# Expert sum behind the selection, maxima turned two slots earlier, counts in another order

## The diff under test

Three pieces of order change; no instruction is added or taken away.

1. The sum of the first expert half (`residual`, r = 24) goes on DVE from `stage`, ahead of the selection, to `late`, behind it, in the same slot 13.
2. The maxima of the head group g are turned and copied in slot 4g + 2 (`max_group`), not in slot 4g + 4, where the group's first transposed scores need them; so in slots 2, 6, 10 and 14, not 0, 4, 8 and 12. `ring_marks` follows.
3. `counts_in` gives in each slot the first count of head n + 3, then the third of head n + 2, then (after the norms) the second of head n + 3; before, the third came ahead of the first. POOL's `correct` follows the same order.

```diff
--- before.py
+++ after.py
@@ -431,6 +431,11 @@
     return H <= n < HEADS and n % 2 == 1
 
 
+def max_group(n):
+
+    return n // G if n % G == G // 2 and 0 <= n < HEADS else None
+
+
 def ring_marks(own, older):
 
 
@@ -438,9 +443,9 @@
     q_middle, q_last = {2: 1}, {0: 1, 3: 4}
     count, marks = 0, {}
     for n in slots(own, older):
-        if own and n % G == 0 and 0 <= n - G < HEADS:
+        if own and max_group(n) is not None:
             count += 1
-            marks["max", n // G - 1] = count
+            marks["max", max_group(n)] = count
         if own and second_of_pair(n - PV_LAG):
             count += 1
         if own and 0 <= n - LAG < HEADS:
@@ -529,7 +534,7 @@
 
         def counts_in(n, half):
 
-            return [(head, j) for head, j in ((n + 2, 2) if half == 0 else (None, 2), (n + 3, half))
+            return [(head, j) for head, j in ((n + 3, half), (n + 2, 2) if half == 0 else (None, 2))
                     if head is not None and H <= head < HEADS]
 
         count_order = [c for n in range(-S_AHEAD, HEADS) for half in range(2) for c in counts_in(n, half)]
@@ -665,12 +670,12 @@
 
                     max_items = [0]
 
-                    def turn_max(n):
-
-                        pe.wait_ge(s["neg_ready"], n // G)
+                    def turn_max(g):
+
+                        pe.wait_ge(s["neg_ready"], g + 1)
                         ps = bank()
                         for a in range(G):
-                            last = nc.tensor.matmul(ps[MAX_ROW:MAX_ROW + 2, a * P:(a + 1) * P], k["neg_max"][:, (n // G - 1) % 2, a, :],
+                            last = nc.tensor.matmul(ps[MAX_ROW:MAX_ROW + 2, a * P:(a + 1) * P], k["neg_max"][:, g % 2, a, :],
                                                     identb[:, :], start=True, stop=True)
                         last.then_inc(s["filled"], 1)
                         max_items[0] = items[0]
@@ -850,8 +855,8 @@
                             gates[0] = items[0]
 
                     for n in slots(own, older):
-                        if own and n % G == 0 and 0 <= n - G < HEADS:
-                            turn_max(n)
+                        if own and max_group(n) is not None:
+                            turn_max(max_group(n))
                         if own and second_of_pair(n - PV_LAG - 1):
                             fold(n - PV_LAG - 1)
                         if own and 0 <= n - PV_LAG < H:
@@ -989,9 +994,9 @@
                             copy(unsentT[:, :], ps)
 
                     for n in slots(own, older):
-                        if own and n % G == 0 and 0 <= n - G < HEADS:
-                            h0 = n % H - G if n % H else H - G
-                            copy(qT[MAX_ROW:MAX_ROW + 2, (n - G) // H % 2, h0:h0 + G, :],
+                        if own and max_group(n) is not None:
+                            h0 = n % H // G * G
+                            copy(qT[MAX_ROW:MAX_ROW + 2, n // H % 2, h0:h0 + G, :],
                                  full()[MAX_ROW:MAX_ROW + 2, :].rearrange("p (a n) -> p a n", n=P))
                         if own and second_of_pair(n - PV_LAG):
                             copy(o_part[:, :], full()[:, 0:P])
@@ -1339,8 +1344,6 @@
                             link(nc.vector.max(gate_m[:, :], gate_r[:, :]))
                             nc.vector.tensor_scalar(unsent[:, :], gate_r[:, :], gate_m[:, 0:1], OFF, ALU.is_lt, ALU.mult)\
                               .then_inc(s["gated"], 1)
-                        elif r == 24:
-                            residual(t)
                         elif r == 26:
                             ps = dfull()
                             nc.vector.tensor_tensor(X[:, t % XR, :], X[:, t % XR, :], ps[:, 0:D], ALU.add).then_inc(s["drained"], 1)
@@ -1348,7 +1351,9 @@
                             nc.vector.sem_inc(s["out_ready"], 1)
 
                     def late(r, t):
-                        if r == 13:
+                        if r == 24:
+                            residual(t)
+                        elif r == 13:
                             ps = dfull()[:, 0:H * VE].rearrange("p (h e) -> p h e", e=VE)
                             link(nc.vector.tensor_scalar(rden[:, :, :], ps[:, :, DH:VE], FEAT_EPS, None, ALU.add))
                             link(nc.vector.reciprocal(rden[:, :, :], rden[:, :, :]))
```

## What the kernel has to compute

```python
scores = (einsum('bihk,bjhk->bhij', qh_re, kt_re) + einsum('bihk,bjhk->bhij', qh_im, kt_im)) / math.sqrt(dh)
scores = scores * exp(log_decay)
scores = where(tril, scores, -inf)
attn = softmax(scores)
vals, _ = top_k(attn, kk)                 # kk = ceil(0.0487 * 1024) = 50
mask = attn >= vals[..., -1:]
attn = attn * mask / sum(attn * mask)
out = einsum('bhij,bjhd->bihd', attn, v) @ Wo
...
x = x + attention(layernorm(x))           # layer 0
x = x + ffn(layernorm(x))                 # butterfly up, gelu, butterfly down
x = x + layernorm(linear_attention(layernorm(x)))      # layer 1
x = x + experts(layernorm(x))             # 8 experts of 256, the best of each row
```

## Where the time went without the edit

| | |
|---|---|
| median of 3 runs | 4350.78 us (4350.11 to 4366.71) |
| the profiled execution | 4368.12 us, span 4366.4 us, mean granted clock 0.745 |
| PE busy | 3215.2 us, 74% |
| DVE busy | 3321.2 us, 76% |
| ACT busy | 2512.1 us, 58% |
| POOL busy | 1544.9 us, 35% |
| HBM | 15.30 MB read, 4.19 MB written |

### Its profile

The page is one execution under the profiler, slowest core; times in us unless marked ns, Lnnn a source line. Parts: engine busy times, 40 slices in busy tenths (PEclk is TensorE's granted clock), DMA queues, the critical chain, the costliest instruction groups (busy, mean ns, idle before and its releaser), DMA issues. The chain is left out here.

```text
span 4366.4 us, 72054 instructions
## 1 busy us (share of the span) xinstructions
PE 3215.2 (74%) x23376; PEld 2511.4 (58%) x23376; DVE 3321.2 (76%) x9003; ACT 2512.1 (58%) x5468; POOL 1544.9 (35%) x3759
## 2 busy tenths in 40 slices
PE   2368887778667778877766777788776678877787
PEld 1256665656545666655554665666564466656566
DVE  5877788896487788889468778888829778888861
ACT  1256667665246666776426666667723566666652
POOL 2254344431135433443114444433312543444220
PEclk8577778777767777777777777777776777777777
DMA  3000000000000000000000000000000000000000
GB/s 107 1 1 4 4 4 1 4 2 5 3 4 1 4 4 4 4 1 2 5 3 4 4 2 3 4 3 3 1 8 3 1 4 4 4 1 4 2 3 3
DMA packets 23915, 24.89 MB, mean 6 GB/s; under 512 B 6278, under 2 KB 22679, under 8 KB 23450
## 3 DMA queue, kind: packets, MB, share of 16 engines
q1 hardware_dynamic: 13198, 12.11, 0.9%
q10 hardware_dynamic: 10252, 7.38, 0.6%
HBM read 15.30 MB, written 4.19 MB: 4 GB/s over the span
## 5 line engine op out<-in xcount | busy, mean ns | idle before, releaser
L931 ACT ACTIVATE signs<-scores,limit 128x256 bf16<-128x256 f32 (+6 forms) x896 | 742.1, 828 | 484.9 <-POOL limit L1079 403.7
L1260 DVE MAX8 tops<-rest 128x8 f32<-128x256 f32 (+6 forms) x896 | 741.9, 828 | 31.4 <-DVE rest L1253 0.3
L939 ACT ACTIVATE probs<-ring 128x512 f32<-128x512 f32 (+3 forms) x768 | 375.6, 489 | 392.9 <-PE ring L690 363.8
L689 PE MATMUL ring<-qT,kT 128*128 128x128 bf16 x2304 | 407.7, 255 | 246.8 <-ACT qT L888 122.9
L1085 POOL TENSOR_SCALAR rank_at<-sums 128x1 f32<-128x1 f32 x448 | 98.2, 219 | 1226.7 <-ACT signs L931 1221.1
L689 PEld LDWEIGHTS ring<-qT,kT 128*128 128x128 bf16 x2304 | 269.5, 118 | 326.4 <-issue 183.0
L1209 DVE TENSOR_SCALAR_CACHE_REDUCE scores<-sring 128x512 f32<-128x512 f32 (+3 forms) x768 | 400.9, 544 | 41.2 <-PE sring L663 37.9
L690 PE MATMUL ring<-identb,drop 128*128 128x128 bf16 x2304 | 408.5, 255 | 0.0
L931 ACT ACTIVATE signs<-scores,first_limit 128x256 bf16<-128x256 f32 (+6 forms) x448 | 371.1, 828 | 53.6 <-ACT signs L931 1.6
L1253 DVE SCALAR_TENSOR_TENSOR rest<-scores,limit 128x256 f32<-128x256 f32 (+6 forms) x448 | 393.9, 879 | 10.3
L1082 POOL TENSOR_SCALAR limit<-sums,step_size,limit 128x1 f32<-128x1 f32 x448 | 228.2, 509 | 472.0 <-ACT signs L931 472.0
(11 more groups left out here) (200 smaller groups left out, 7419.7 us busy)
## 6 DMA issues: line engine op xcount, KB each, us to landing
w<-in_W ACTq DMA_DIRECT2D x2, 2048.0 KB, 11.1
X<-in_x SPq DMA_DIRECT2D x32, 128.0 KB, 2.0
out<-X SPq DMA_DIRECT2D x32, 128.0 KB, 1.7
down_rows<-in_W_con ACTq DMA_DIRECT2D x1, 1024.0 KB, 5.5
up_rows<-in_W_expT SPq DMA_DIRECT2D x1, 1024.0 KB, 11.0
w_qkv<-in_WqkvT SPq DMA_DIRECT2D x1, 768.0 KB
down_tree<-in_down_tree ACTq DMA_DIRECT2D x1, 512.0 KB
up_tree<-in_up_tree SPq DMA_DIRECT2D x1, 512.0 KB
```

What stands on the lines that cost most here:

```text
L689: nc.tensor.matmul(ps[:, j * P:(j + 1) * P], kT[:, h, keys], qT[:, t % 2, h, :], start=(j == 0), stop=False)
L931: nc.scalar.activation(signs[:, 0:width], scores[:, n % NS, 0:width], ACT.Sign, bias=at, scale=-1.0, accum_out=sums[:, n % NR, j:j + 1]).t ...
L939: nc.scalar.activation(probs[:, ex[0] % NP, 0:cw], ps[:, 0:cw], ACT.Exp, scale=1.0 / SCALE)\
L1260: nc.vector.max(tops[:, i:i + 8], left).then_inc(s["dve_step"], 1)
```

## A guess before measuring

DVE was taken to set the pace, idle 160 us per batch, nearly always waiting for PE. Terms 96 + 25 + 22 = 143 us off the median 4350.8 gave 4208 us, range 4145 to 4295.

## Timing with the edit

Change in run time: -3.6%.

The kernel after takes 4201.89 us (median of 4 runs, 4185.73 to 4202.40) against 4350.44 us of the kernel before on the same chip: a ratio of 0.964, 95% interval 0.9617 to 0.9662. That is 6 us from the predicted 4208. As the experiments show, the time came from another part of the change than the one that the prediction paid most for.

What follows compares the result with a forecast made beforehand.

Steps and rivals of the forecast that it cites:

- the signs that were to show it right: Among others: residual's wait mostly gone, L821 of slot 12 at 3.7 us, DVE's wait for L761 down by a third.
- the largest term: Slots 12 to 15: 4.0 us for each of six tiles in four batches, 96 us; bounds 2.4 and 5.5 each.
- the 0.2 above: Slot 14: copy delays second L821 by up to 0.6 us, slot 13's gelus lose a 0.8 us POOL wait; 0.2 gained.
- Sum behind the selection: Slot 13: DVE 5.5 us earlier; only as much stays as PE gets earlier, the rest becomes wait at L1346.
- the sum only moves: Rival, 0.10: PE comes no earlier, the whole 5.5 us turns up at L1346; 47 us remain, 4304.
- Maxima earlier: Slot 12: the 2.82 us idle before L689 goes, L697 comes 2.35 us earlier; slots 6 and 10 pay the copy from POOL's wait.
- The clock: Slot 12: without PE's idle gap the clock stays high in most tiles and L821 takes 2.0 us less.
- (a): Slots 9 and 10: gelus start earlier, so DVE's wait for L761 shrinks; 0.9 us in 7 tiles x 4, 25 us.
- (b): Slot 7: the stack's copies to qT and kT, then L636 and gram_sum, come 0.9 us earlier; 22 us.
- the late third count: Rival, 0.04: third count ends 1.15 us later, delaying POOL's far flag and PE's L697; 4463, or + 23 to 4231.
- The slow clock after slot 12: Rival, 0.22: PE's clock stays slow after slot 12; gain 109 us, 4242.
- The clock rises elsewhere too: Rival, 0.10: L760, at 5.41 us, also runs at the fast clock; 1.7 us x 28 = 48 more, 4160.

Runs made afterwards that it cites:

- the added copy: The kernel after with one more ScalarE copy of 768 columns ahead of each second count; 4342.32 us, ratio 0.9976 to the kernel before.
- the filled gap: The kernel before with the last score matmuls of slot 12 repeated in TensorE's idle time ahead of the transposed scores; 4324.65 us, ratio 0.9918.

## Review

### Why the prediction came out, point by point

**What bounds the kernel:** right. DVE sets the pace, and its waits for PE are what shrank. Of the signs that were to show it right, one fell short (DVE's wait for L761 fell from 122.7 to 89.1 us, 27% and not a third), and the others came, though the largest term was wrong: none of them told what the counts do from what the other two pieces do.

**The sum by places:** per batch, times four, from the table: slots 12 to 15 gained 107 us (term 96), slot 10 32 (25), slot 7 21 (22), the others 12 (0): 172 by these slots, 182 between the two profiles, 148.5 in the medians, 143 predicted. The places were right, the causes were not.

**The step that failed** is the one that gave the largest term, 96 us, to the sum, the maxima and the clock, and left to the counts in slots 12 to 15 only "the 0.2 above" and the 0.94 us by which `v` was to be copied earlier, some 27 us in 24 tiles (an estimate): "ACT's idle time is not on the path by itself; three of its results are". The two pieces without the counts lose 7.2 us per batch in these slots, where the term without the counts' share has a gain of some 17. The counts alone gain 16.6 there, 66 us in four batches against those 27; they give 142 us in all, where the prediction had 47 and those 27. ACT's copies, exponentials and gelus are a chain through every slot (a count, the copy of `v`, the transposed scores, the exponentials, the next count), and each slot held some 0.94 us of waiting; the rows of tile 5 in the kernel with sum and maxima show it for the gelus, the added copy for the chain as a whole. The prediction followed this chain to three of its ends and let the rest count for nothing. That the total fits is luck: what was left out of the counts was about what was paid too much for the other two, and both are felt at the same DVE instruction.

**Sum behind the selection:** its own caution, that "the rest becomes wait at L1346", held more than its forecast did. Alone it is the rival "the sum only moves". On the counts it brings 0.4 to 0.8%.

**Maxima earlier:** mis-sized. In tile 5 L697 comes 1.7 us earlier against DVE (from the end of slot 11's `drop` to L697 it was 7.57 us and is 5.87), not 2.35. The 2.35 do not follow from the figures beside them: `v` freed at 1802.83 and 1.37 us from the first L689 to L697 make 1804.2, which is 1.65 earlier. And 0.94 of it was to come from `v` being copied without ACT's wait; against DVE `v` is freed no earlier, 5.49 us behind the same `drop` in both kernels. What is gained is the copy of 0.59 us that is no longer awaited, and that only four matmuls, at full clock, are left behind the wait. Its price in slot 6 was put on ACT's time ("paid by the POOL wait that goes"); it is a bank of `ring`, PE's wait for `oT` (91.6 us against 32.5). In slot 10 PE's wait for `unsentT` has grown too, from 10.2 to 16.9 us in the run.

**The clock:** right for slot 12. L826 of slot 12 takes 3.72 us in 15 of the 18 instances of tiles 2 to 7 in batches 2 to 4 (2 before), and the filled gap showed its 2.0 us, and that they can be lost again in slot 11. In the whole run the second expert matrix costs 44.6 us less on PE, and the first matrix of the dense feed-forward (L752, now L757, slots 8 and 9) 24.3 more; in tile 5 of the second batch its 32 matmuls take 5.68 us at a granted clock of 0.66, 3.82 us at 1.00 before. The groups of PE before, then after (times | busy us, mean ns | idle before):

```profile
L821 PE MATMUL dring<-w,scratch 128*128 128x256 f32 x1024 | 299.9, 458 | 7.8 <-ACT scratch L951 7.3
...
L752 PE MATMUL ring<-xnT,m_up 128*128 128x128 f32 x1024 | 145.0, 309 | 0.0
```

```profile
L826 PE MATMUL dring<-w,scratch 128*128 128x256 f32 x1024 | 255.3, 406 | 6.4 <-ACT scratch L956 6.4
...
L757 PE MATMUL ring<-xnT,m_up 128*128 128x128 f32 x1024 | 169.3, 342 | 0.0
```

The Trainium skill ("TensorE: Matmul & The Clock Gate", section "HAM oscillation — how this bites in real kernels") has the stretch behind an idle wait start slow; the trace agrees in the kernel with sum and maxima too, where the clock was 1.00 ahead of a gap of 2.45 us and 0.52 behind it; it does not agree at the 1.91 us at the same place of the kernel before, with 1.00 behind them. Which gaps are followed by a slow stretch and which are not, these runs do not show; the gap of slot 12 alone was tried. Why L757 is slower after was not tried.

**Counts, (a) and (b):** right in size. With the counts alone slot 10 gives 6.4 and slot 7 6.7 us per batch, 26 and 27 us in all (25 and 22).

**Rivals:** the late third count did not come; PE's wait for the far flag fell. The slow clock after slot 12 missed. "The clock rises elsewhere too" came in part, at the place that it named: the sixteen matmuls of L760 (now L765) take 3.72 us in 30 of 32 tiles, 19 before, and cost 18.0 us less on PE (122.4 against 140.4), where it had 48; at L757 the clock fell.

**Open:** which of ACT's results carries the 0.4 us for each us was not taken apart beyond the slots of the table. With the sum and the maxima in place the counts are worth more than the added copy took back: from 1.0030 to 0.9640 or 0.9612 is 170 to 182 us, beside 157. What the rest is was not tried.

### What to carry to other kernels

An engine at 58% of the span can still hold up the engine that sets the pace when a short wait stands in its queue in every step of a loop: price such a wait by putting a dummy of the same length there (0.42 us of time for each us here), not by following a few of its results. Fill it with work that is ready, as the third count here, before moving work on the engine that waits at the far end; a wait covered there alone only comes back at the next meeting of the two. And pieces of a change that share one chain are not to be summed: test each alone and each left out.

### What was not expected of the hardware

More matmuls made the kernel faster: 552 repeated matmuls in 24 idle gaps of TensorE (2.0 us of them in tile 5 of the second batch, 1776.03 to 1778.04) took 37 us off 4362. And the clock's fall turned up at other places with changes that did not touch them: the expert matmuls of slot 11 took 1.22 us in place of 0.71 for four, with the sum and the maxima moved, and also with nothing but the gap of slot 12 filled.
